# Masked keys of the later head tiles from GpSimd, and a 2 + 3 split of five PSUM banks

## What was changed

Tiles after the first get their masked keys in two steps. ScalarE makes one plain copy of the K bank into a new SBUF buffer (KC), which frees the bank, and GpSimd makes each head's masked keys from that copy (KP). GpSimd takes KP tasks in the order of the same task list, among its causal selects on the exponentials and its splitting of the experts' weights. Score products get two banks and transposed scores three, instead of three and two. A wrapper leaves out waits whose semaphore value the engine has already waited for. The matmuls on zeros that keep TensorE busy are moved from the task bodies into the task lists (WARM) at the same places and in the same numbers.

```diff
-S_BANKS, T_BANKS = 3, 2
+S_BANKS, T_BANKS = 2, 3
...
+class Once:
+    def __init__(self, engine):
+        self.engine, self.seen = engine, {}
+
+    def wait_ge(self, semaphore, value):
+        if self.seen.get(semaphore.name, 0) < value:
+            self.seen[semaphore.name] = value
+            self.engine.wait_ge(semaphore, value)
...
@@ tensor, kind "S"
-            if i == att.per - 1:
+            if s:
+                pe.wait_ge(sem["later_keys"], (s - 1) * att.per + i + 1)
+            elif i == att.per - 1:
                 self.slot("K", s).wait_read(pe)
             else:
-                pe.wait_ge(sem["keys_ready"], s * (att.per - 1) + i + 1)
+                pe.wait_ge(sem["keys_ready"], i + 1)
@@ scalar
+        if kind == "KC":
+            s = k[0]
+            slot = self.slot("K", s)
+            slot.wait_ready(act)
+            if s > 1:
+                act.wait_ge(sem["later_keys"], (s - 1) * att.per)
+            nc.scalar.activation(sh["keys"][:, :], slot.bank, ACT.Copy).then_inc(slot.read, 1)
         if kind == "KE":
             s, i = k
             slot, h = self.slot("K", s), s * att.per + i
-            if h >= HEAD_KEYS:
-                act.wait_ge(sem["t_ready"], self.transposed(h - HEAD_KEYS, len(att.units) - 1) + 1)
@@ vector, kind "MP"
-            for tile in att.score_tiles:
-                self.slot("S", s, *tile).wait_read(dve)
+            self.slot("S", s, *att.score_tiles[-1]).wait_read(dve)
@@ gpsimd
+        if kind == "KP":
+            att, (s, i) = self.att, k
+            h, w, keys = s * att.per + i, self.w, self.shared["keys"]
+            if i == 0:
+                self.slot("K", s).wait_read(pool)
+                wait_all(pool, w["hot_ready"])
+            if h >= HEAD_KEYS:
+                pool.wait_ge(self.sem["t_ready"], self.transposed(h - HEAD_KEYS, len(att.units) - 1) + 1)
+            hot = w["hot"][:, i:i + 1]
+            if att.causal:
+                last = self.nc.gpsimd.tensor_scalar(self.head_keys(h), keys[:, :], hot, None, ALU.mult)
+            else:
+                last = self.nc.gpsimd.tensor_scalar(self.head_keys(h), keys[:, :], hot, w["k_rows"][:, i:i + 1], ALU.mult,
+                                                    ALU.add)
+            last.then_inc(self.sem["later_keys"], 1)
...
+def later_keys(tasks, warm):
+    out = []
+    for task in tasks:
+        out += [("WARM", n, *((("PV",) if to is None else to))) for at, n, to in warm if at == task]
+        if task[0] == "KE" and task[1]:
+            out += [("KC", task[1])] * (task[2] == 0) + [("KP", *task[1:])]
+        else:
+            out.append(task)
+    return out
...
-            "qs": sb("qs", [P, 4, S], F32R),
+            "qs": sb("qs", [P, 4, S], F32R), "keys": sb("keys", [P, S]),
```

More of the change, by code:

```diff
@@ L56, in __init__ @@
         self.copies = 1 if causal else 2
-        self.keep = {"MC": 14 * BANK, "HT": (4 if causal else 31) * BANK, "HT1": 2 * BANK, "M": (3 if causal else 0) * BANK, "OT": 2 * BANK, "KB": (2 if causal else 0) * BANK, "K": 2 * BANK, "Q": (1 if causal else 0) * BANK,
-                     "M0": 3 * BANK,
-                     "S": [0] * self.tiles if causal else [BANK, 0, 0, 0]}
         self.score_rows = [[(3, 0)], [(2, 0)], [(1, 0), (0, 256)]] if causal else [[(q, 0)] for q in reversed(range(TB))]
@@ L219, in wait, with dma_start @@
         engine.wait_ge(semaphore, value)
+class Once:
[5 more added lines that the diff above has]
+            self.engine.wait_ge(semaphore, value)
+    def dma_start(self, dst, src):
+        return self.engine.dma_start(dst, src)
 def wait_all(engine, waits):
@@ L410, in __init__ @@
         self.sem = {n: sem(f"{name}_{n}") for n in (
-            "masked", "keys_ready", "hn_ready", "high_ready", "max_chain", "max_ready", "t_ready", "p_ready",
+            "masked", "keys_ready", "later_keys", "hn_ready", "high_ready", "max_chain", "max_ready", "t_ready", "p_ready",
             "pv_ready", "ot_ready", "rec_ready")}
@@ L448, in tensor @@
         dk = att.dk
[L449 to L452, removed]
+        if kind == "WARM":
+            n, *task = k
+            if task == ["PV"]:
+                bank = pv
+            elif task[0] == "T":
+                bank, before = self.transposed_bank(self.transposed(*task[1:]))
+                wait(pe, sem["p_ready"], before)
+            else:
+                slot = self.slot(*task)
+                slot.wait_free(pe)
+                bank = slot.bank
+            sh["clock"].keep(pe, bank, n * BANK)
         if kind in self.KINDS:
@@ L456, in tensor @@
             if kind == "HT":
-                sh["clock"].keep(pe, pv, att.keep["HT1" if k[0] else "HT"])
                 pe.wait_ge(sem["hn_ready"], k[0] + 1)
@@ L460, in tensor @@
             if kind in ("QB", "KB"):
-                if kind == "KB" and k[0] == 0:
-                    sh["clock"].keep(pe, pv, att.keep["KB"])
                 self.slot("HT", *k).wait_read(pe)
@@ L465, in tensor @@
             if kind in ("Q", "K"):
-                if k[0] == 0:
-                    sh["clock"].keep(pe, pv, att.keep[kind])
                 for half in range(len(HALVES)):
@@ L473, in tensor @@
                 wait_all(pe, w["v_ready"])
-            if kind == "S":
-                first = att.causal and k == (0, 0, 0)
-                sh["clock"].keep(pe, pv, 4 * BANK if first else att.keep["S"][k[0]])
             if kind == "M":
-                if k[0] in (0, att.tiles - 1) and att.keep["M" if k[0] else "M0"]:
-                    slot.wait_free(pe)
-                    sh["clock"].keep(pe, bank, att.keep["M" if k[0] else "M0"])
                 pe.wait_ge(sem["max_ready"], k[0] + 1)
             if kind == "OT":
-                if not att.causal and k[0] == att.groups - 1:
-                    slot.wait_free(pe)
-                    sh["clock"].keep(pe, bank, att.keep["OT"])
                 pe.wait_ge(sem["ot_ready"], att.copies * (sum(k) + 1))
@@ L1272, in tensor @@
         if kind == "XT":
-            if k:
-                self.shared["clock"].keep(pe, self.shared["pv"], 20 * BANK)
             self.quantize_x.wait_done(pe, k)
@@ L1288, in tensor @@
         if kind == "TR":
-            if k == self.HB:
-                self.shared["clock"].keep(pe, self.shared["pv"], 4 * BANK)
             self.quantize_hid[k % self.HB].wait_done(pe, k // self.HB)
@@ L1419, in sync, with first_tasks @@
         sp.wait_ge(self.sem["stored"], 16 * (TB // self.HB))
-def adaln_two_layers(nc, i, out):
-    L0, L1 = Attention("a", 16, True), Attention("c", 8, False)
+def later_keys(tasks, warm):
[4 more added lines that the diff above has]
+            out += [("KC", task[1])] * (task[2] == 0) + [("KP", *task[1:])]
+        else:
+            out.append(task)
+    return out
+def first_tasks(L0):
     turned = [("HT", 0), ("HT", 1)]
@@ L1444, in adaln_two_layers, with second_tasks @@
     a_tasks += [("W3L", 2), ("W3L", 3), ("P1", 0), ("P1", 1), ("P2", 0), ("P2", 1)]
+    return later_keys(a_tasks, [
+        (("MC", 0), 14, None), (("HT", 0), 4, None), (("HT", 1), 2, None), (("KB", 0), 2, None), (("K", 0), 2, None),
+        (("Q", 0), 1, None), (("S", 0, 0, 0), 4, None), (("M", 0), 3, ("M", 0)),
+        (("M", L0.tiles - 1), 3, ("M", L0.tiles - 1))])
+def second_tasks(L1):
+    turned = [("HT", 0), ("HT", 1)]
+    halves = [(kind, half) for kind in ("KB", "QB") for half in range(len(HALVES))]
+    first = lambda att: [("K", 0), ("KE", 0, 0), ("Q", 0)] + [("KE", 0, i) for i in range(1, att.per)]
     c_tasks = L1.tasks(turned + halves + first(L1) + [("K", 1)],
@@ L1464, in adaln_two_layers @@
                 ("X", 0), ("TR", 2), ("DF", 1), *two[5:], ("TR", 3), ("DN", 1), ("X", 1)]
+    return later_keys(c_tasks, [
+        (("HT", 0), 31, None), (("HT", 1), 2, None), (("K", 0), 2, None),
+        *[(("S", 0, *tile), 1, None) for tile in L1.score_tiles], (("M", 0), 3, ("M", 0)),
+        (("MP", L1.tiles - 1), 3, ("M", L1.tiles - 1)), (("OT", L1.groups - 1), 2, ("OT", L1.groups - 1)),
+        (("XT", 1), 20, None), (("TR", Fp4Phase.HB), 4, None)])
+def adaln_two_layers(nc, i, out):
+    L0, L1 = Attention("a", 16, True), Attention("c", 8, False)
+    a_tasks, c_tasks = first_tasks(L0), second_tasks(L1)
     FP4_KINDS = ("F1", "XT", "GU", "GV", "FQ", "TR", "DF", "DN", "X")
@@ L1610, in _ @@
         def _(sp):
+            sp = Once(sp)
             sp.dma_start(X[:, :, :], i["x"].rearrange("(t p) d -> p t d", p=P)).then_inc(loaded["x"], 16)
@@ L1650, in _ @@
         def _(pool):
+            pool = Once(pool)
             def zeros(n, phase):
@@ L1709, in _ @@
                     low_down(pool, *k)
-                elif kind == "T":
+                else:
                     A.gpsimd(pool, kind, *k)
@@ L1745, in _ @@
             for kind, *k in c_tasks:
-                if kind in FP4_KINDS:
-                    fp4.gpsimd(pool, kind, *k)
+                (fp4 if kind in FP4_KINDS else C).gpsimd(pool, kind, *k)
         @block.vector
```

(5 more changed lines are left out.)

## The computation

```python
h = _layernorm(x) * (1 + ca) + sa
x = x + ga * _L0_attn_ref(h, ...)    # softmax(QK^T/sqrt(8) + alibi, causal) V, 16 heads
h = _layernorm(x) * (1 + cb) + sb
x = x + gb * _L0_ffn_ref(h, ...)     # 8 experts, top 2
...                                  # second modulation
x = x + ga * _L1_attn_ref(h, ...)    # softmax(QK^T/sqrt(16)) V, 8 heads
x = x + gb * _L1_ffn_ref(h, ...)     # silu(q4(h) q4(Wg)) * (q4(h) q4(Wu)), quantized again, times q4(Wd)
```

## Where the time went without the edit

| | |
|---|---|
| median of 3 runs | 220.96 us |
| profiled execution, its own time | 219.86 us |
| span of the profiled (slowest) core | 218.1 us |
| cores' spans | 215.7 to 218.1 us |
| busy PE / PEld / DVE / ACT / POOL | 197.3 / 118.6 / 155.9 / 115.5 / 85.2 us |
| layer 0 attention, window 24 to 37 us | PE 12.21, DVE 9.44, ACT 11.39, POOL 7.89 of 13 us |
| window 37 to 55 us | PE 16.81, DVE 12.70, ACT 11.02, POOL 14.15 of 18 us |
| layer 1 attention, window 150 to 163 us | PE 11.58, DVE 11.73, ACT 6.49, POOL 0 of 13 us |
| window 163 to 180 us | PE 16.82, DVE 12.62, ACT 12.39, POOL 0 of 17 us |

### Its profile

The page is one execution under the profiler, slowest core; times in us unless marked ns, Lnnn a source line. Parts: engine busy times, 40 slices in busy tenths (PEclk is TensorE's granted clock), DMA queues, the critical chain, the costliest instruction groups (busy, mean ns, idle before and its releaser), DMA issues.

```text
span 218.1 us, 3267 instructions; the slowest of 8 cores (215.7 to 218.1 us)
## 1 busy us (share of the span) xinstructions
PE 197.3 (90%) x982; PEld 118.6 (54%) x982; DVE 155.9 (71%) x456; ACT 115.5 (53%) x225; POOL 85.2 (39%) x100
## 2 busy tenths in 40 slices
PE   7999789989988889999999998977989999998773
PEld 2545466456645437776677684444546445263453
DVE  0558877658776576899699854955988666459892
ACT  2664987585765534545535354056098575451340
POOL 8100483976567344778799942310000001001000
PEclk9999999999999999999999999999999998899799
DMA  4699920000000054056990000000000000000001
GB/s 112 136 240 315 301 66 0 3 0 0 2 5 0 3 106 138 3 100 109 239 225 5 0 0 3 0 2 0 2 0 3 0 0 0 3 0 0 0 7 46
DMA packets 9087, 11.85 MB, mean 54 GB/s; under 512 B 2839, under 2 KB 5847, under 8 KB 9070
## 3 DMA queue, kind: packets, MB, share of 16 engines
q1 hardware_dynamic: 8350, 10.85, 20.2%
q10 hardware_dynamic: 720, 0.79, 1.4%
HBM read 11.35 MB, written 0.28 MB: 53 GB/s over the span
## 4 chain that ended last, share of the span: by engine, by line
PE 63%; DVE 16%; ACT 12%; issue 4%; DMA 2%; POOL 1%; ACTq 0%; DVEq 0%
PE banks L904 11%; PE banks L545 9%; PE banks L564 8%; PE banks L527 6%; PE banks L943 4%; PE banks L509 4%; ACT a_pt L642 3%; PE banks L258 3%; DMA X<-in_x 2%; ACT a_head_keys L629 2%; PE banks L580 2%; PE banks L1305 2%; ACT c_pt L642 1%; PE banks L531 1%; PE banks L1887 1%
## 5 line engine op out<-in xcount | busy, mean ns | idle before, releaser
L258 PE MATMUL banks<-zeros_bf 128*128 128x512 bf16 x138 | 36.6, 399 | 1.4 <-POOL zeros_bf L1691 1.4
L704 DVE CUSTOM_DVE_ANT_0 last_weights<-banks,mask 128x256 bf16<-128x256 f32 (+2 forms) x64 | 28.3, 488 | 9.8 <-PE banks L527 9.3
L642 ACT ACTIVATE a_pt<-banks 128x384 f32<-128x384 f32 (+1 forms) x48 | 23.5, 533 | 4.8 <-PE banks L545 4.3
L707 DVE TENSOR_REDUCE c_negmax<-banks 128x1 f32<-128x512 f32 x32 | 20.6, 684 | 5.3 <-PE banks L527 5.3
L258 PEld LDWEIGHTS banks<-zeros_bf 128*128 128x128 bf16 x138 | 13.6, 102 | 17.5 <-issue 5.6
L306 POOL TENSOR_TENSOR f_rstd<-f_mv,power 128x2 f32<-128x2 f32 x2 | 1.5, 727 | 53.3 <-DVE f_mv L292 53.3
L642 ACT ACTIVATE c_pt<-banks 128x512 f32<-128x512 f32 x32 | 17.7, 600 | 7.7 <-PE banks L545 7.2
L545 PE MATMUL banks<-qs,a_head_keys 128*128 128x256 f32 (+2 forms) x64 | 18.3, 349 | 2.8 <-ACT a_pt L642 1.7
L1688 POOL TENSOR_TENSOR w_low<-w_raw,w_high 128x704 fp32r<-128x704 f32 x8 | 13.4, 1698 | 17.3 <-DVE maxparts L719 17.0
L527 PE MATMUL banks<-a_head_keys,qs 128*128 128x256 f32 (+2 forms) x64 | 19.8, 363 | 0.2 <-issue 0.2
L904 PE MATMUL banks<-moe_y_high,w_high 128*128 128x512 f32 x44 | 18.5, 421 | 0.2
(11 more groups left out here) (247 smaller groups left out, 410.0 us busy)
## 6 DMA issues: line engine op xcount, KB each, us to landing
moe_rows<-moe_share_dram SPq DMA_DIRECT2D x8, 256.0 KB, 9.3
w_raw<-in_W1T SPq DMA_DIRECT2D x2, 704.0 KB, 11.5
w_raw<-in_W2T SPq DMA_DIRECT2D x2, 704.0 KB, 14.9
moe_rows<-moe_share_dram SPq DMA_DIRECT2D x4, 192.0 KB, 8.2
w_raw<-in_W3P SPq DMA_DIRECT2D x1, 704.0 KB, 16.1
w_single<-in_W3S SPq DMA_DIRECT2D x1, 704.0 KB, 17.1
wv_wide<-in_Wv SPq DMA_DIRECT2D x1, 512.0 KB, 5.0
moe_rows<-moe_share_dram SPq DMA_DIRECT2D x4, 128.0 KB, 10.1
```

The lines of the kernel that those rows point to most:

```text
L258: self.nc.tensor.matmul(bank[:, 0:n], self.zeros[:, 0:P], self.zeros[:, 0:n], start=True, stop=True)
L642: nc.scalar.activation(sh["pt"][:, g % 2, h % 4, start:start + width], self.transposed_bank(n)[0][:, 0:width], ACT.Exp)\
L704: last = nc.vector.tensor_tensor_reduce(sums, bank[:, c:c + keys], sh["mask"][:, S - keys:S], 1.0, LOWEST, ALU.add, ALU.max, top)
L707: last = nc.vector.tensor_reduce(top, bank[:, c:c + keys], AX.X, ALU.max)
```

## On the chip

Slower: a run takes 4.7% more time than it did.

| | before | after |
|---|---|---|
| median | 220.97 us (4 runs) | 231.31 us (4 runs, 230.23 to 231.98) |
| ratio | 1 | 1.0467, 95% interval 1.0443 to 1.049 |
| span of the profiled core | 218.1 us | 229.4 us |

The kernel became 10.3 us slower; 219.1 us was forecast. These lines are from the page of the kernel after: its spans and busy times, TensorE's granted clock in 40 equal slices (9 is 90% or more of full speed), the engines' shares of the chain that ended last, and GpSimd's key products and weight splitting.

The account below looks back on a forecast made before the run. It took TensorE as nearly always busy in attention, the chain otherwise running mostly through ScalarE. Terms: -1.9 - 0.6 - 0.5 - 0.3 + 1.0 + 0.4 = -1.9 us, giving 219.1 us, 8 times in 10 within 216.6 to 221.2 us.

Parts of the forecast that it names:

- GpSimd's price, 1.0 us for late keys: Attention: GpSimd's added key products, twelve in layer 0 and six in layer 1, come late at times, costing 1.0 us.
- way to the other side: Attention: 1.5 us key products delay score products and selects, two score banks starve VectorE; 222.5 us (any slower outcome 0.19).
- 1.9 us gained from ScalarE's relief: Layer 0, later tiles: one plain copy replaces four key copies on ScalarE; of about 4.3 us on the chain, 1.9 gained.
- Banks and omitted waits, 0.9 us: Third transposed-score bank cuts TensorE's wait for exponentials in attention, 0.6 us gained; omitted waits gain 0.3 us.
- Layer 1, 0.5 us: Layer 1's attention: the change gains 0.5 us there.
- 0.4 us in the last phase: Last phase: with two score banks the second transposition must await VectorE's last gated product, costing 0.4 us.

## Review

### Why the prediction was wrong

The main cause of the 10.3 us is the length of one GpSimd instruction, the single-multiply tensor_scalar of 128x512 that makes a masked key in layer 0. It took 1.57 us, twelve times, in a queue that also holds the causal selects for which TensorE waits. Written as multiply and add of zero, with nothing else changed, it took 0.69 us and the kernel fell from 231.31 to 218.77 us, below the 220.93 us of before.

**Step by step.**

- *GpSimd's price, 1.0 us for late keys: this step failed.* The prediction had bounded one product at 0.6 to 1.5 us from a cast of 704 columns (0.77 us) and a tensor_scalar of 128 columns (0.56 us), and then charged 1.0 us for all keys that come late. Layer 0's twelve products measured 1.57 us each, just past the upper end, and cost the kernel over 12 us: 231.31 us with them, 218.77 us with short ones, 218.12 us with layer 0's keys made by ScalarE again. The 128-column row was the same instruction, a single multiply, and the profile of the kernel before had one more, of 1 column:

```profile
L1604 POOL TENSOR_SCALAR c_bqk<-c_bqk 128x1 f32<-128x1 f32 x1 | 0.2, 229 | 0.0
```

  The two rows give a slope of 0.33 us for 127 columns, so an estimate of 1.5 us for 512. They should have outweighed the cast, which is another instruction.
- *How lateness spreads: also missed in size.* The prediction's way to the other side named the right mechanism (keys at 1.5 us, and selects pushed back behind them), but gave it 222.5 us, and put 0.19 on any slower outcome. It counted the keys, and hardly the queue. Before the change GpSimd was busy 24.46 of 36.5 us in this part of layer 0; with twelve products of 1.57 us it was busy 40.69 of 48.6 us. The chain followed its queue without a gap from 21.96 to 40.59 us. TensorE stood idle three times, for 1.82, 2.04 and 2.23 us, each time for a causal select of 0.6 us that stood behind keys, the first time behind 6.6 us of weight splitting as well. With that splitting moved behind the keys and the products as long as ever, the third of layer 0's four products of maxima started at 51.6 us instead of 58.1 (49.8 before the change), but the moved block then held TensorE for 14.0 us and the kernel took 239.41 us. The other half of that way, two score banks that let VectorE run dry, was not the loss: with the banks back at three and two the kernel took 230.80 us.
- *The clock: not in the prediction.* After the first two of these idle gaps the granted clock fell to 0.50 for about 10 us, and a second time around the third; it was 0.82 on average over layer 0's middle, where it had been 1.00 before. With 27 matmuls on zeros in the gaps, which took away no wait, the clock stayed at 1.00 on six of eight cores and the kernel took 227.99 us: about 3.9 us of layer 0's 12.4 us delay are the clock. The Trainium skill, "TensorE: Matmul & The Clock Gate", Part 1, says that the array's clock follows how busy the engine has lately been, at 1.2 or 2.4 GHz; by that the gaps cost more than their own length, and the traces agree, with 0.50 after them and 1.00 once they are filled. The cores fit it too: the two with the highest mean clock, 0.975, ended at 224.9 and 225.4 us, the two with the lowest, 0.946 and 0.947, at 228.3 and 229.4 us.
- *1.9 us gained from ScalarE's relief: not there.* With layer 0's keys back on ScalarE the kernel took 218.12 us, with fast keys on GpSimd 218.77 us, and the last product of maxima started at a median of 59.2 and 59.9 us. Moving layer 0's keys gains nothing even at 0.69 us each. The chain leaves ScalarE's copies and passes GpSimd's queue in their place: with fast keys, on one core, it stays there from 43.37 to 50.13 us, 2.69 us of it for four keys.
- *Banks and omitted waits, 0.9 us: about right in layer 0, wrong in sign for the banks in layer 1.* With layer 0's keys on ScalarE, two score banks and the waits left out, layer 0 reached its last product of maxima at 59.2 us instead of 60.4, 1.2 us sooner; what the banks and what the waits gave there was not separated. In layer 1 the split cost time, as the next item shows.
- *Layer 1, 0.5 us: right in size.* From its query and key products to the second half's transposition (L1305, L1278 before) it went from 58.2 to 57.7 us on the two profiled cores, and from 57.1 to 56.4 us on cores whose clock was 1.00 throughout. With the changed kernel's banks put back at three and two it was 55.8 us on such cores: the other changes together, the keys on GpSimd among them, gave about 1.3 us, and the split took 0.6 us back. GpSimd has 5.3 us of work in 49 us there.
- *0.4 us in the last phase: not seen.* From the first product of that half (L1311, L1284 before) to the start of the last addition (L1429, L1404 before) it is 12.0 us both times, with two banks as with three.

With fast keys the kernel took 218.77 us, close to the 219.1 us that were forecast. That is luck and doesn't bear out the sum, whose largest gain wasn't there. Of the 2.2 us that this kernel is faster than before, some 0.6 us lie ahead of layer 0's last product of maxima, 0.3 us from there to layer 1 and 0.6 us in layer 1; the rest was not traced.

The Trainium skill, "GPSIMD Engine Reference", section 3.1, puts the best case of a simple loop at 769 ns for 512 elements, and section 4.1 calls operations with one input roughly line-rate. The two-operation form is at that best case with a column as the addend, 767 ns, and below it with zero, 692 ns; the single multiply, at 1,568 ns, is twice as long. In both the measurement decides.

### What to carry to other kernels

Price a moved operation from rows of the same instruction and form, with a slope from two sizes if there are any, and if the bounds straddle the point where it starts to hurt, work out both ends. When work moves to an engine with an in-order queue, look at what stands behind it there: here a select of 0.6 us behind 4.6 us of keys was a wait of 2 us for TensorE, and TensorE's clock then added to it. If a GpSimd tensor_scalar with one operation is slow, a second, idle operation may make it faster, as it did here for a multiply by a column.

### What was not expected of the hardware

- A GpSimd tensor_scalar of 128x512 float32 with one multiply by a column took 1,568 ns, and with an added zero 692 ns, in the same place of the same kernel. Why the form with less arithmetic is slower, no run shows.
- After two idle gaps of TensorE of about 2 us each, starting 5 us apart, the granted clock was halved for some 10 us, from 41.3 to 51.6 us, though TensorE was busy in nearly all of that time; matmuls on zeros in such gaps won back 3.3 us of the kernel's time while doing no useful work.
- The split of five PSUM banks, two for score products and three for transposed scores, cost layer 1 0.6 us: 56.4 us against 55.8 with three and two, on cores with a clock of 1.00.
